# Rows 0 and 1 as one group, a third tile of W loaded, a summing turn in layer two, and new instruction orders

**Profiler page.** One profiled execution on the slowest core, in us unless ns is written; L12 is line 12 of the kernel. 1 busy time (PEld: TensorE's weight loads), 2 busy tenths in 40 slices (PEclk: granted clock), 3 DMA queues, 4 the chain that ended last, 5 costly groups with the idle time before them and its releaser, 6 DMA issues.

```text
span 116.1 us, 2437 instructions; the slowest of 8 cores (114.9 to 116.1 us)
## 1 busy us (share of the span) xinstructions
PE 104.4 (90%) x795; PEld 64.4 (56%) x795; DVE 84.5 (73%) x306; ACT 53.8 (46%) x218; POOL 31.0 (27%) x79
## 2 busy tenths in 40 slices
PE   5945879999979999999999999999999999999910
PEld 4732544745653776467752835333566666679800
DVE  1599999869998498976899095127787801999982
ACT  5363798887790869265591878022400002010110
POOL 2000004030045006617248637814424400000000
PEclk9999999999999999999999999999999999999995
DMA  1999899999999999999981500500000000002100
GB/s 61 186 241 293 222 343 313 342 359 308 289 347 285 304 341 340 301 303 347 332 292 69 181 0 0 181 6 0 0 0 3 0 6 0 0 0 92 49 23 23
DMA packets 8220, 19.68 MB, mean 170 GB/s; under 512 B 1040, under 2 KB 2320, under 8 KB 8208
## 3 DMA queue, kind: packets, MB, share of 16 engines
q1 hardware_dynamic: 8064, 19.47, 53.7%
q10 hardware_dynamic: 144, 0.07, 0.2%
HBM read 19.01 MB, written 0.52 MB: 168 GB/s over the span
## 4 chain that ended last, share of the span: by engine, by line
PE 66%; DMA 15%; SPq 13%; DVE 2%; issue 1%; ACT 0%; DVEq 0%
PE acc L576 22%; PE acc L617 18%; DMA v_sb<-in_v 15%; SPq L972 12%; PE banks L594 8%; PE banks L554 7%; PE banks L617 6%; PE banks L627 1%; PE banks L569 1%; SPq L979 1%; PE banks L604 1%; PE banks L587 1%; PE banks L566 0%; SPq L968 0%; DVE k_sb L880 0%
## 5 line engine op out<-in xcount | busy, mean ns | idle before, releaser
L576 PE MATMUL acc<-k_sb,z_sb 128*64 128x512 f32 x128 | 30.9, 603 | 0.0
L688 ACT ACTIVATE k_sb<-banks 128x256 f32<-128x256 f32 (+1 forms) x71 | 23.9, 362 | 5.8 <-PE banks L594 5.5
L792 DVE TENSOR_TENSOR banks<-v_sb,banks 128x512 f32<-128x512 f32 (+3 forms) x36 | 21.7, 607 | 6.4 <-PE banks L554 6.1
L667 ACT ACTIVATE k_sb<-banks 128x512 f32<-128x512 f32 (+3 forms) x36 | 18.2, 549 | 9.6 <-PE banks L569 5.6
L804 DVE SCALAR_TENSOR_TENSOR k_sb<-banks,k_sb 128x512 f32<-128x512 f32 (+3 forms) x36 | 21.6, 604 | 1.1 <-ACT k_sb L667 0.2
L617 PE MATMUL acc<-v_sb,u_both 128*64 128x256 f32 (+1 forms) x184 | 21.4, 390 | 0.0
L554 PE MATMUL banks<-ident,v_sb 128*128 128x128 f32 x121 | 18.9, 277 | 0.7 <-DMA v_sb<-in_v 0.6
L594 PE MATMUL banks<-ident,k_sb 128*128 128x128 f32 x113 | 17.2, 276 | 0.3 <-DVE k_sb L804 0.3
L617 PEld LDWEIGHTS acc<-v_sb,u_both 128*64 128x64 f32 x184 | 12.9, 137 | 7.7 <-issue 0.9
L554 PEld LDWEIGHTS banks<-ident,v_sb 128*128 128x128 f32 x121 | 13.8, 140 | 5.8 <-DMA v_sb<-in_v 2.4
L594 PEld LDWEIGHTS banks<-ident,k_sb 128*128 128x128 f32 x113 | 13.0, 141 | 6.6 <-DVE k_sb L804 5.4
(11 more groups left out here) (66 smaller groups left out, 96.0 us busy)
## 6 DMA issues: line engine op xcount, KB each, us to landing
v_sb<-in_v SPq DMA_DIRECT2D x21, 512.0 KB, 16.2
v_sb<-in_v SPq DMA_DIRECT2D x20, 256.0 KB, 8.5
k_sb<-in_w SPq DMA_DIRECT2D x2, 512.0 KB, 10.7
k_sb<-in_x SPq DMA_DIRECT2D x1, 512.0 KB, 3.5
v_sb<-in_v SPq DMA_DIRECT2D x2, 128.0 KB, 6.4
z_sb<-in_x SPq DMA_DIRECT2D x2, 128.0 KB, 11.3
z_sb<-in_x SPq DMA_DIRECT2D x1, 256.0 KB, 19.0
out_x<-k_sb SPq DMA_DIRECT2D x1, 256.0 KB, 4.0
```

Source lines behind the costliest of these rows:

```text
L576: mm = pe.matmul(acc[C * h:C * (h + 1), pair, :], z_sb[:, place(m), :], k_row(m, 2 * pair + h), start=(m == 0), stop=True, skip_group_chec ...
L667: act.activation(strip(m, c), bank, ACT.Sigmoid).then_inc(gate_ready, 1)
L688: act.activation(dst, src, ACT.Copy, accum_out=row_parts[:, place(q), turned_slot(g):turned_slot(g) + 1]).then_inc(kt_kept, 1)
L792: v.tensor_tensor(out, rows, other, ALU.add).then_inc(s_ready, 1)
```

**Timings so far.**

| | us |
| --- | --- |
| median of 3 runs | 118.11 (117.93 to 118.4) |
| the profiled execution, its time | 117.82 |
| its span on the slowest core | 116.1 |
| TensorE matmul busy | 104.4 (90%) |
| VectorE busy | 84.5 (73%) |
| ScalarE busy | 53.8 (46%) |
| GpSimd busy | 31.0 (27%) |

**Computes.**

```python
# x: (8, 2048, 64), adj: (8, 2048, 2048), U: (2048, 16)
def layer0(x, W, U, w_scale):
    Ws = 0.5 * (W + swapaxes(W, -1, -2))
    K = Ws * sigmoid(U @ U.T)[None]
    d = rsqrt(maximum(K.sum(-1), 1e-12))
    K = K * d[:, :, None] * d[:, None, :]
    return w_scale * einsum('bnm,bmc->bnc', K, x)

def layer1(nodes, edges):
    A = edges + eye(N)
    out = einsum('bij,bjd->bid', A, nodes) / sum(A, axis=2, keepdims=True)
    return where(isnan(out), 0, out)

x = layernorm(x + layer0(x, adj, U, w_scale))
x = layernorm(x + layer1(x, adj))
```

**Change tried.**

- Rows 0 and 1 form one group, as all later pairs of rows do, and their blocks of V lie in pairs in SBUF. V then comes in 36 transfers where it came in 45, and with the three of W that makes 39.
- W is loaded for a third tile, rows 14 and 15 of the last chunk (its upper columns alone), late, like that of rows 12 and 13. Strips 38 and 39 are not turned by TensorE any more.
- In the two last pieces of layer two the turn is no transposition against the identity, but a multiplication by a matrix of 130 columns ("turner"), which holds the identity's columns and, behind each 64 of them, a column of minus ones that yields the negated sum. VectorE then leaves out its reduction and the separate product for the last feature in these pieces.
- The step orders of TensorE, ScalarE, VectorE and GpSimd are new.

```diff
...
-GROUPS = [(0, 1), (1, 2)] + [(m, m + 2) for m in range(2, NB, 2)]
+GROUPS = [(m, m + 2) for m in range(0, NB, 2)]
...
-        if j == 0 and b < 2:
-            at = first * G + b * rows + a - first
-        else:
-            at = first * G + b // 2 * 2 * rows + (a - first) * 2 + b % 2
+        at = first * G + b // 2 * 2 * rows + (a - first) * 2 + b % 2
...
-X_PARTS, X_GROUPS = [(0, 4), (4, 8), (8, NB)], (0, 2, 4)
+X_PARTS, X_GROUPS = [(0, 4), (4, 8), (8, NB)], (0, 1, 3)
...
-LOADED_GROUPS, LOADED_COLS = (6, 7), NC_ - 1
+LOADED_GROUPS, LOADED_COLS = (5, 6, 7), NC_ - 1
...
 PE_ORDER = """
-    move0 stat0 move3 move1 strip0 move2 gate0 gate1 strip1 gate2 gate3 gate4 stat1 strip2 gate5 turn0.2 gate6
...
+    move0 stat0 move3 strip0 move1 gate0 move2 gate1 strip1 gate2 gate3 strip2 gate4 gate5 gate6 own0 strip3
+    gate7 gate8 strip4 gate9 gate10 gate11 strip5 stat1 gate12 turn0.1 gate13 strip6 gate14 gate15 gate16 stat2
+    gate17 strip7 gate18 gate19 strip8 stat3 strip9 prod0.0 prod0.1 strip10 gate20 own1 gate21 strip11 prod1.1
+    turn0.4 gate22 gate23 strip12 gate24 strip13 turn0.5 turn0.7 prod1.0 strip14 gate25 gate26 turn0.3 turn0.2
+    strip15 gate27 turn0.6 gate28 strip16 strip17 prod2.0 prod2.1 prod3.0 turn1.2 strip18 prod3.1 strip19 own2
+    turn1.7 turn1.6 strip20 turn1.4 turn1.5 strip21 turn2.3 strip22 strip23 turn1.3 strip24 strip25 gate29
+    prod4.0 gate30 prod4.1 prod5.1 own3 strip26 turn2.6 turn2.4 gate31 strip27 turn2.5 gate32 turn2.7 strip28
+    strip29 prod5.0 gate33 prod6.1 prod7.1 strip30 turn3.4 own4 strip31 turn3.7 turn4.5 strip32 turn3.6 strip33
+    prod6.0 prod7.0 gate34 gate35 prod8.1 prod8.0 turn3.5 own5 turn4.6 gate36 turn5.6 turn5.7 turn4.7 prod9.1
+    prod10.0 gate37 gate38 prod9.0 prod10.1 own6 gate39 turn6.7 own7 prod11.1 prod12.0 prod11.0 prod13.0
+    prod14.0 prod15.0 prod12.1 y0.0 y0.1 prod14.1 prod15.1 prod13.1 layer0.0 layer1.0 y1.0 y1.1 layer2.0
+    layer3.0 layer0.1 layer1.1 layer4.0 layer5.0 layer2.1 layer6.0 layer7.0 layer8.0 layer9.0 layer10.0
+    layer11.0 layer12.0 layer13.0 layer14.0 layer15.0 layer3.1 layer4.1 layer5.1 out0 layer6.1 layer7.1 layer8.1
...
 DVE_ORDER = """
...
+    center7 scale7 turner0 norm0 last0 norm1 last1 norm2 last2 norm3 last3
...
+SUMMED = [n for n, (_, q0, q1) in enumerate(PIECES) if q1 - q0 == 1]
+
+
 def ln2_steps(piece):
 
     _, q0, q1 = piece
-    return 7 + 2 * 2 * (q1 - q0)
+    return (5 if PIECES.index(piece) in SUMMED else 7) + 2 * 2 * (q1 - q0)
...
+            if n in SUMMED:
+                pe_wait(pe, turner_made, 5)
+                for h in range(2):
+                    t = pe.matmul(yn2_bank[n][C * h:C * (h + 1), 0:2 * Z1],
+                                  y2_sb[:, pair, q0 * P + C * h:q0 * P + C * (h + 1)], turner[:, :],
+                                  start=True, stop=True, tile_position=(0, C * h))
+                t.then_inc(yn2_ready, 1)
+                return
...
-        def dve_ln2(v, n):
+        def dve_turner(v):
+            v.memset(turner[:, :], 0.0).then_inc(turner_made, 1)
+            v.wait_ge(turner_made, 1)
+            for h in range(2):
+                own = ident[:, C * h:C * (h + 1)]
+                v.tensor_copy(turner[:, Z1 * h:Z1 * h + C], own).then_inc(turner_made, 1)
+                v.tensor_reduce(turner[:, Z1 * h + C:Z1 * (h + 1)], own[:, 1:C], AX.X, ALU.add, negate=True).then_inc(turner_made, 1)
+
+        def dve_ln2_quotients(v, n, done):
             piece = PIECES[n]
             pair, q0, q1 = piece
-            t, sq = of_piece(t2, piece), of_piece(sq2, piece)
+            t = of_piece(t2, piece)
             yn = yn2_bank[n][:, 0:(q1 - q0) * P].rearrange("p (n c) -> p n c", c=C)
             first, end = 2 * (pair * G + q0), 2 * (pair * G + q1)
-            done = sum(ln2_steps(p) for p in PIECES[:n])
-            v.wait_ge(yn2_ready, n + 1)
             products = yn[:, :, 1:C]
             v.reciprocal(of_piece(rden, piece), yn[:, :, 0]).then_inc(ln2_step, 1)
             v.tensor_reduce(of_piece(last, piece), products, AX.X, ALU.add, negate=True).then_inc(ln2_step, 1)
@@ -870,6 +884,21 @@
             v.wait_ge(ln2_step, done + 2)
             v.tensor_tensor(t[:, :, C - 1], of_piece(last, piece), of_piece(rden, piece), ALU.mult).then_inc(ln2_step, 1)
 
+        def dve_ln2(v, n):
+            piece = PIECES[n]
+            pair, q0, q1 = piece
+            t, sq = of_piece(t2, piece), of_piece(sq2, piece)
+            first, end = 2 * (pair * G + q0), 2 * (pair * G + q1)
+            done = sum(ln2_steps(p) for p in PIECES[:n])
+            v.wait_ge(yn2_ready, n + 1)
+            if n in SUMMED:
+                yn = yn2_bank[n][:, 0:2 * Z1].rearrange("p (n c) -> p n c", c=Z1)
+                v.reciprocal(of_piece(rden, piece), yn[:, :, 0]).then_inc(ln2_step, 1)
+                v.wait_ge(ln2_step, done + 1)
+                v.tensor_tensor(t, yn[:, :, 1:Z1], spread(of_piece(rden, piece)), ALU.mult).then_inc(ln2_step, 1)
+                done -= 2
+            else:
+                dve_ln2_quotients(v, n, done)
             v.wait_ge(ln2_step, done + 4)
...
             first, end = GROUPS[t[0]]
-            rows = quad_rows(quad_group(t[0]), t[1])[:, first % G:(end - 1) % G + 1, :]
-            sp.dma_start(rows, w_in[LOADED_TILES.index(t)]).then_inc(rows_in[t], 16)
+            c0 = first % G * P if t in LATE_TILES else 0
+            rows = quad_rows(quad_group(t[0]), t[1])[:, first % G:(end - 1) % G + 1, c0:]
+            sp.dma_start(rows, w_in[LOADED_TILES.index(t)][:, :, c0:]).then_inc(rows_in[t], 16)
...
```

More of the change, by code:

```diff
@@ L155 @@
 TURNED_STRIPS = [n for n in range(NS) if n not in LOADED_STRIPS]
-DIAGONAL_FIRST = [min(n for n in TURNED_STRIPS if chunk_of(STRIPS[n][0]) == c == STRIPS[n][1]) for c in range(NC_)]
+DIAGONAL_FIRST = [min((n for n in TURNED_STRIPS if chunk_of(STRIPS[n][0]) == c == STRIPS[n][1]), default=None)
+                  for c in range(NC_)]
 def turned_no(s):
@@ L212 @@
-    layer8.2 layer9.2 layer10.2 layer11.2 layer12.2 layer13.2 layer14.2 layer15.2 layer0.3 layer1.3 layer2.3
-    layer3.3 layer4.3 layer5.3 out2 layer6.3 layer7.3 layer8.3 layer9.3 layer10.3 layer11.3 layer12.3 layer13.3
-    layer14.3 layer15.3 out3
+    move0 stat0 move3 strip0 move1 gate0 move2 gate1 strip1 gate2 gate3 strip2 gate4 gate5 gate6 own0 strip3
+    gate7 gate8 strip4 gate9 gate10 gate11 strip5 stat1 gate12 turn0.1 gate13 strip6 gate14 gate15 gate16 stat2
+    gate17 strip7 gate18 gate19 strip8 stat3 strip9 prod0.0 prod0.1 strip10 gate20 own1 gate21 strip11 prod1.1
@@ L215 @@
+    layer9.1 layer10.1 layer11.1 layer12.1 layer13.1 layer14.1 layer15.1 layer0.2 layer1.2 layer2.2 layer3.2
+    out1 layer4.2 layer5.2 layer6.2 layer7.2 layer8.2 layer9.2 layer10.2 layer11.2 layer12.2 layer13.2 layer14.2
+    layer15.2 layer0.3 layer1.3 layer2.3 layer3.3 layer4.3 layer5.3 out2 layer6.3 layer7.3 layer8.3 layer9.3
+    layer10.3 layer11.3 layer12.3 layer13.3 layer14.3 layer15.3 out3
 """
 ACT_ORDER = """
-    stack1 gate0 gate1 gate2 gate3 gate4 gate5 turn0.2 gate6 gate7 gate8 turn0.1 gate9 gate10 gate11 gate12
@@ L218 @@
[L218 to L222, removed]
@@ L223 @@
-    set0 out0 root0 out1 root1 out2 root2 out3 root3 store0
+    stack1 gate0 gate1 gate2 gate3 gate4 gate5 own0 gate6 gate7 gate8 gate9 gate10 gate11 gate12 turn0.1 gate13
+    gate14 gate15 gate16 gate17 gate18 gate19 own1 gate20 gate21 turn0.4 gate22 gate23 gate24 turn0.5 turn0.7
+    gate25 gate26 turn0.3 turn0.2 turn0.6 gate27 turn1.2 gate28 own2 turn1.7 turn1.6 turn1.4 turn1.5 turn2.3
+    turn1.3 gate29 own3 gate30 turn2.6 turn2.4 gate31 turn2.5 gate32 turn2.7 gate33 turn3.4 own4 turn3.7 turn4.5
@@ L224 @@
+    turn3.6 gate34 gate35 turn3.5 own5 turn4.6 turn5.6 gate36 turn5.7 turn4.7 gate37 gate38 own6 turn6.7 gate39
+    own7 y0.0 y0.1 y1.0 y1.1 set0 out0 root0 out1 root1 out2 root2 out3 root3 store0
 """
 DVE_ORDER = """
-    move0 stat0 move3 strip0 move1 k0 move2 strip1 k1 stat1 strip2 k2 strip3 k3 strip4 degree0 k4 stat2 strip5
-    k5 strip6 k6 stat3 strip7 k7 strip8 degree1 k8 strip9 k9 strip10 k10 strip11 k11 strip12 k12 strip13 k13
-    strip14 k14 degree2 strip15 k15 degree3 strip16 k16 strip17 k17 strip18 strip19 k18 k19 strip20 k20 degree4
@@ L229 @@
[L229 to L233, removed]
+    move0 stat0 move3 strip0 move1 k0 strip1 move2 k1 strip2 k2 strip3 k3 strip4 k4 strip5 stat1 k5 strip6 k6
@@ new lines @@
+    degree0 stat2 strip7 k7 strip8 degree1 strip9 k8 stat3 k9 strip10 k10 strip11 k11 strip12 k12 strip13 k13
+    strip14 k14 degree2 strip15 k15 degree3 strip16 strip17 k16 k17 strip18 k18 strip19 k19 strip20 k20 strip21
+    degree4 k21 strip22 k22 degree5 strip23 k23 strip24 k24 strip25 k25 strip26 k26 degree6 strip27 k27 degree7
+    strip28 strip29 k28 k29 strip30 k30 strip31 k31 degree8 strip32 k32 strip33 k33 strip34 strip35 degree9 k34
+    k35 degree10 degree11 strip36 strip37 k36 strip38 degree12 k37 k38 strip39 degree13 k39 degree14 degree15
@@ L234 @@
```

(15 more changed lines are left out.)

**Predicted.** TensorE was taken to set the end from about 20 us, VectorE being the fuller engine before. Savings of 0.33, 0.5 and 0.15 us summed to 1.0 us, giving 117.1 us, range 116.2 to 118.2 us.

**After the run.** The kernel now needs 0.64% less time.

The changed kernel takes 117.89 us as the median against 118.14 us for the kernel before on the same chips; the ratio is 0.9936, with a 95% interval of 0.9912 to 0.9961. That is 0.64% less, about 0.75 us. The ratio compares the fast executions alone, 11 of the 18 of the changed kernel. Over all 18 of each kernel the medians lie only 0.25 us apart, and the changed kernel scatters more: 116.61 to 119.96 us against 117.68 to 119.47 us. The profiled execution took 117.79 us, with a span of 116.1 us on its slowest core.

What follows compares the result with a forecast made beforehand.

Steps and rivals of the forecast that it cites:

- Three transpositions fewer: On TensorE, in the chain: four transpositions take 0.44 us, so removing three was to save 0.33 us.
- Larger transfers for rows 0 and 1: V transfers before 35 us: merged small pieces land the one awaited at 34.3 us some 1 us earlier, saving 0.5 us.
- 0.15 us from VectorE's chain at the very end: End of the kernel: reduction and small product leave VectorE's path, saving about 0.15 us; summing turn cost-neutral within 0.05 us.
- The way to the other side: TensorE, 8 to 20 us: later strips and turns lose 1.5 us, time 118.6 us; slower by over 0.5% given 0.14.

**Why the prediction came out right in time, and where its sum was wrong.**

The main cause of the 0.64% is that TensorE changes less often between full-width matmuls (a stationary matrix of 128 columns: the transpositions and most gates) and half-width ones at a tile position (64 columns, two side by side: the products and layer two). It is nearly full from about 35 us to 110 us, and each change costs it 0.15 us there. The new order changes 6 times less in layer one (19 for 25, gates that run in halves counted with the products), and the summing turn, made of two halves, saves two more in layer two, around the turn of the third piece. When six of these changes were put back by cutting three clusters of products in two, with the same instructions, the stretch from row 4's first product to the end of layer one's products grew by 0.88 us on the fastest core, and the time was again that of the kernel before (ratio 0.9998, 0.9959 to 1.0038, for 0.9936 with the change as it is).

Step by step:

- *Three transpositions fewer, 0.33 us.* Right, and if anything small. With the third tile of W taken back the same stretch took 0.46 us more at the least.
- *Larger transfers for rows 0 and 1, so that TensorE waits 0.5 us less before 35 us.* The step that failed. The idle time did leave the place that was named: between 30 and 35 us TensorE is busy for 4.94 us as the mean of the cores, for 4.41 us before. But it came back earlier. Between 5 and 20 us TensorE is busy for 10.70 us, for 11.91 us before, and the start of row 4's first product came later, at 45.18 us for 44.60 us. The orders hold 0.45 us more work ahead of that point and two changes fewer, 0.15 us in all, so 0.4 us of it is added waiting; in three more executions of kernels with this or nearly this early part the point lay at 45.5 to 45.9 us. By the trace's own, rougher count of TensorE's waits up to there, 0.31 us more are for V and 0.35 us more for blocks that VectorE has not written. That the first part comes from strips of V that must now wait for a tile of two rows fits this, but no run shows it by itself. Nor was there a faster supply to gain from: between 5 and 15 us the rate rose from 268 to 311 GB/s as the mean of the cores, between 15 and 20 us it fell from 336 to 250 GB/s, and by 20 us a core had moved 4.88 MB, for 4.92 MB before. Halving the large transfers again gave a ratio of 0.9984 (0.9952 to 1.0017), against 0.9936 (0.9912 to 0.9961): perhaps some tenths of a us for the larger pieces, not shown beyond the scatter.
- *0.15 us from VectorE's chain at the very end, with the summing turn costing what it replaces to within 0.05 us.* Wrong place, right size. VectorE's chain is 0.12 us shorter, and TensorE's turn with two halves of 130 columns takes 0.12 us longer, so the end stays as it was. The 0.19 us that the summing turn brings lie on TensorE ahead of it, since the turn of the third piece stands between matmuls of layer two and needs no change of kind any more; with the summing turn alone in the kernel before, TensorE took 7.30 us for 7.49 us from the turn of the second piece to that of the last.
- *What the sum left out.* Six changes of kind in layer one, 0.9 us. They could be read from the kernel before: a cluster of four product matmuls takes 1.01 us and one of eight 1.87 us, so that a cluster costs 0.15 us beside its work, and its neighbours lose 0.15 us more. The two order strings show 25 changes and 19.
- *The way to the other side: TensorE gets its first strips and turns later and loses 1.5 us between 8 and 20 us.* It did happen, with 1.2 us less of busy time between 5 and 20 us; a part was caught up later. As the mean of the cores, layer one lost 1.22 us of work and changes (0.32 + 0.90) and ended 0.66 us earlier, so that waiting took back 0.56 us. Some cores pay more: one waited 2.2 us for V between 5 and 25 us, and its span was 116.1 us while the others had 113.8 to 115.7 us. The time is that of the slowest core, so this scatter keeps the gain below the 1 us of a typical core: in the 18 executions of the changed kernel the median core took 114.2 to 115.4 us and the slowest one 114.9 to 118.2 us.

The forecast was 117.1 us, in a range of 116.2 to 118.2 us; the changed kernel took 117.89 us, and 0.75 us less where 1.0 us was forecast. That the sum came so near is luck: a missed term of 0.9 us stood in for a term of 0.5 us that had the wrong sign as a whole.

Whether the fewer changes need the pairing of rows 0 and 1, or could be had by a new order alone, stays open: no kernel was run that pairs the rows and keeps the 25 changes in its whole order. That fewer changes do not pay in any order was shown. In the kernel before, three products moved beside others save six changes, and the kernel became slower, ratio 1.0125 (1.0067 to 1.0184), as TensorE then reached a turn before VectorE had written its strip: five transpositions and the wait behind them took 1.19 us for 0.55 us.

**What to carry to other kernels.**

Where TensorE is full, count what its order costs beside the work: each change between full-width matmuls and those at a tile position took 0.15 us here, and a small step in the middle of the other kind can often be written in that kind's shape, as the summing turn is. Put clusters together only as long as the moved work was not filling a wait. When tiles are made larger for the sake of the transfer rate, look at when the first tile is complete on the slowest core and at the bytes moved by then, not at the rate of one window. When idle time leaves one window, look whether it went to an earlier one.

**What was not expected of the hardware.**

- A cluster of half-width matmuls among full-width ones costs TensorE 0.30 us beside its work, 0.15 us a change, with nothing waiting for anything; work at 0.109, 0.86 and 0.213 us for a block turned, a product and 512 gate columns, and 0.15 us a change, gives the stretches from row 4's first product to the end of layer one's products in four kernels (before, changed, with six changes put back, with the third tile of W taken back: 31.66, 30.29, 31.19 and 30.62 us) to within 0.4 us of the least that their cores took (31.82, 30.48, 31.36 and 30.94 us).
- The landing of the first tiles of V differs between cores and executions by far more than the effect under study: the first strip started between 7.2 and 9.0 us on nearly all cores, and once at 11.36 us, with a wait of 4.1 us for V.
- The order and size of the transfers moved the rate from one window to another (up by 43 GB/s between 5 and 15 us, down by 86 GB/s between 15 and 20 us), and the bytes moved by 20 us stayed the same to within 1%.
